# An adaLN block with attention and an expert layer: an earlier copy, b2's parts one step earlier, and unread matmuls on TensorE

**Trace summary.** How to read it: one execution, slowest core, us unless ns; L and a number is a source line. 1 busy time by engine, 2 the same in 40 slices (tenths; PEclk the granted TensorE clock), 3 DMA queues, 4 the chain that set the end, 5 groups by cost and what they waited for, 6 DMA issues and landing times.

```text
span 258.3 us, 5448 instructions
## 1 busy us (share of the span) xinstructions
PE 219.1 (85%) x1799; PEld 147.2 (57%) x1799; DVE 194.9 (75%) x621; ACT 169.8 (66%) x397; POOL 141.9 (55%) x232
## 2 busy tenths in 40 slices
PE   0766696997998888997988987999788999999993
PEld 0335464764665567564665654665434658666783
DVE  1478789859689999899698897797675767755374
ACT  2055766689699898897887977986546780553330
POOL 8603022157588896799757524554828926291620
PEclk9999997579799997999999999999979999999998
DMA  6523789473452443452422610000000000010011
GB/s 165 119 54 120 210 190 239 119 178 82 141 152 82 122 127 82 114 138 82 131 57 81 156 37 1 5 0 5 0 0 3 1 3 21 20 44 0 0 41 42
DMA packets 19474, 20.43 MB, mean 79 GB/s; under 512 B 1399, under 2 KB 17414, under 8 KB 18382
## 3 DMA queue, kind: packets, MB, share of 16 engines
q1 hardware_dynamic: 18758, 19.76, 28.7%
q10 hardware_dynamic: 688, 0.33, 0.4%
HBM read 14.70 MB, written 5.26 MB: 77 GB/s over the span
## 4 chain that ended last, share of the span: by engine, by line
PE 49%; DVE 20%; ACT 18%; issue 9%; DMA 2%; ACTq 0%; DVEq 0%
PE bank L863 11%; ACT msk L547 8%; PE bank L845 7%; DVE nmax L1103 5%; ACT PT L535 4%; PE bank L762 4%; DVE msk L1074 3%; PE bank L932 3%; DMA yt<-in_w_o 2%; PE bank L874 2%; PE bank L741 2%; PE bank L719 2%; DVE nmax L1099 2%; PE bank L808 2%; PE bank L828 2%
## 5 line engine op out<-in xcount | busy, mean ns | idle before, releaser
L481 POOL TENSOR_SCALAR_AFFINE_SELECT PT<-PT 128x256 f32<-128x256 f32 (+1 forms) x96 | 45.3, 485 | 47.6 <-ACT PT L535 46.0
L535 ACT ACTIVATE PT<-bank 128x512 f32<-128x512 f32 x96 | 55.3, 604 | 8.1 <-PE bank L736 5.4
L1103 DVE TENSOR_REDUCE nmax<-bank 128x2 f32<-128x512 f32 x64 | 43.4, 683 | 3.8 <-PE bank L719 3.5
L547 ACT ACTIVATE msk<-w2a,cand 128x512 bf16<-128x512 f32 x59 | 42.0, 719 | 0.0
L453 POOL TENSOR_TENSOR ex<-eul,lg 128x32 f32<-128x32 f32 x4 | 21.7, 5434 | 20.5 <-DVE lg L1165 20.5
L547 ACT ACTIVATE msk<-w1a,cand 128x512 bf16<-128x512 f32 x31 | 22.5, 727 | 9.1 <-DVE cand L1086 9.1
L719 PE MATMUL bank<-Ks,Qs 78*128 78x256 bf16 x128 | 27.5, 299 | 0.0
L741 PE MATMUL bank<-Qs,Ks 80*128 80x256 bf16 x128 | 25.9, 285 | 0.8 <-ACT PT L535 0.4
L762 PE MATMUL bank<-PT,Vx 128*32 128x256 f32 x256 | 21.0, 400 | 4.1 <-ACT nmT L633 4.1
L1099 DVE TENSOR_REDUCE nmax<-bank 128x4 f32<-128x512 f32 x32 | 21.7, 677 | 3.2 <-PE bank L712 3.0
L1074 DVE TENSOR_SCALAR_CACHE_REDUCE msk<-w1a,cand 128x512 bf16<-128x512 f32 x31 | 23.1, 746 | 1.1
(11 more groups left out here) (190 smaller groups left out, 527.4 us busy)
## 6 DMA issues: line engine op xcount, KB each, us to landing
Qs<-parts SPq DMA_DIRECT2D x7, 576.0 KB
Ks<-parts SPq DMA_DIRECT2D x7, 576.0 KB
parts<-part SPq DMA_DIRECT2D x8, 384.0 KB, 2.9
rows_bc<-rows_out SPq DMA_DIRECT2D x8, 192.0 KB, 7.3
x_all<-in_x SPq DMA_DIRECT2D x8, 128.0 KB, 6.3
parts<-part SPq DMA_DIRECT2D x8, 128.0 KB, 3.6
out<-ob SPq DMA_DIRECT2D x3, 256.0 KB, 2.3
Qs<-parts SPq DMA_DIRECT2D x4, 144.0 KB
```

The costliest lines, as they stand in the source:

```text
L481: gp.affine_select(out=v, in_=v, compare_op=ALU.is_ge, fill=0.0, base=0, pattern=[[0, v.shape[1]], [1, P]], channel_multiplier=-1).then_in ...
L535: act.activation(PT[:, e % 2, j], psE[u % 2][:, :], ACT.Exp).then_inc(q["exp_done"], 1)
L547: act.activation(msk[:, col], w[:, :], ACT.Sign, bias=cand[:, col:col + 1].bitcast(F32), scale=-(1.0 - 2.0 ** -24), accum_out=acc[:, col:c ...
L1103: ve.tensor_reduce(nmax[:, b % 2, 1, h:h + 2], bank.rearrange("p (h k) -> p h k", h=2), axis=AX.X, op=ALU.max, negate=True).then_inc(q["ma ...
```

**Starting point.**

- median of 3 runs: 261.29 us (257.47 to 262.03)
- the profiled execution: 260.28 us, span 258.3 us
- mean granted TensorE clock: 0.951
- PE (TensorE matmul) busy: 219.1 us, 85%
- DVE (VectorE) busy: 194.9 us, 75%
- ACT (ScalarE) busy: 169.8 us, 66%
- POOL (GpSimd) busy: 141.9 us, 55%
- chain that ended last: PE 49%, DVE 20%, ACT 18%, issue 9%, DMA 2%

**Computes.**

```python
def reference(x, W_qkv, W_o, W1, b1, W2, b2, ln_gamma, ln_beta, Wr, br, c, wmod):
    # x (8, 256, 128), 16 heads of 8, D_FF 512, 8 experts
    mod = (_silu(c) @ wmod).reshape(8, 6, 1, -1)
    sa, ca, ga, sb, cb, gb = (mod[:, j] for j in range(6))
    ga = (2 * (ga >= 0) - 1) * jnp.maximum(jnp.abs(ga), 0.25)      # gb likewise
    x = x + ga * attn(_layernorm(x) * (1 + ca) + sa, W_qkv, W_o)   # causal softmax with ALiBi slopes
    return x + gb * ffn(_layernorm(x) * (1 + cb) + sb, W1, b1, W2, b2, ln_gamma, ln_beta, Wr, br)

def perturb(w):            # applied to W1, b1, W2, b2 for experts 1 to 7; expert 0 is clean
    s = jnp.sort(jnp.abs(w).ravel())
    k = int(n * 0.1 / 2)
    tier = where(|w| >= s[n - k], -1, where(|w| <= s[k - 1], 1, 0))
    return w + 0.8 * w * tier

def ffn(x, ...):           # the mixture: router probabilities over the experts
    h = layernorm(x) * ln_gamma + ln_beta
    probs = softmax(h @ Wr + br)
    y_e = gelu(x @ W1_e + b1_e) @ W2_e + b2_e
    return sum_e probs_e * y_e
```

**Modification.** Five things. `BIAS_STEP` goes from 32 to 31 and `L_STEP` from 34 to 33, and `b2_masks` moves from step 31 to step 23, so `perturb_b2` runs in step 32 instead of 33. ScalarE copies the turned maxima right behind its sign counts instead of behind the first exponential. From step 5 on, the total comes ahead of `pv` in the steps that turn maxima and behind it in the others (before, it came behind `pv` in all of them). A new function `spare` runs matmuls of 128x128 by 512 columns, bf16, from ones into the bank `psU`, which nothing reads then: nine ahead of the transposes of the weights, four in each of the steps -6 to 4 and two more in each of the steps -3 to 4.

```diff
-ROWS_STEP, VEC_STEP, SIZE_STEP, BIAS_STEP, WO_STEP = -7, -4, 6, 32, 5
+ROWS_STEP, VEC_STEP, SIZE_STEP, BIAS_STEP, WO_STEP = -7, -4, 6, 31, 5
...
-L_STEP = 34
+L_STEP = 33
+B2_MASK_STEP = 23
...
                     sign_count(n, 3, w2a)
                     if alone(n):
                         sign_count(n, 1, w2a)
+                b = batch_at(t, AT_NMT)
+                if b is not None:
+                    act.wait_ge(q["nmT_done"], b + 1)
+                    if b >= 2:
+                        act.wait_ge(mrow_in[b % 2], 16 * (b // 2))
+                    act.activation(nmT[:, b % 2, :], psO[0:2 * NH, 0:S], ACT.Copy).then_inc(q["nmr_done"], 1)
                 b = batch_at(t - 1, AT_T)
...
                 exp_unit(t, 0)
-                b = batch_at(t, AT_NMT)
-                if b is not None:
-                    act.wait_ge(q["nmT_done"], b + 1)
-                    if b >= 2:
-                        act.wait_ge(mrow_in[b % 2], 16 * (b // 2))
-                    act.activation(nmT[:, b % 2, :], psO[0:2 * NH, 0:S], ACT.Copy).then_inc(q["nmr_done"], 1)
                 if t >= B * G:
                     exp_unit(t, 1)
...
             tr(psQ[:, 0:B], c_in[:, :], ident[0:B, 0:B]).then_inc(q["pe_set"], 1)
 
+            ones4 = ones_b[:, :].unsqueeze(1).broadcast_to([P, HG, P])
+
+            def spare(k):
+                for _ in range(k):
+                    mm(psU.rearrange("p (a k) -> p a k", a=HG), ones_b[:, :], ones4, start=True, stop=True)
+
+            pe.wait_ge(q["pool_set"], 1)
+            spare(9)
             pe.wait_ge(q["qkvw_in"], 32)
...
                 if n is not None and t < E_LAG:
                     total(n)
+                    spare(2)
                 s_unit(t, 1)
-                if n is not None and not alone(n) and t >= E_LAG:
+                first = batch_at(t, AT_NMT) is not None
+                if n is not None and first and t >= E_LAG:
                     total(n)
                 pv(t)
-                if n is not None and alone(n) and t >= E_LAG:
+                if n is not None and not first and t >= E_LAG:
                     total(n)
                 s_unit(t, 2)
+                if AT_QK < t < E_LAG:
+                    spare(4)
                 e_unit(t, 2)
...
-                if t == BIAS_STEP - 1:
+                if t == B2_MASK_STEP:
                     b2_masks()
```

**Outcome.** The kernel now needs 3.4% less time.

The changed kernel takes 251.07 us (median; 250.17 to 251.54), the kernel before 260.83 us (257.47 to 262.03) in the same comparison: a ratio of 0.966, 95% interval 0.956 to 0.976. The profiled executions have spans of 248.4 and 258.3 us, mean granted clocks of 0.986 and 0.951.

The account below looks back on a forecast made before the run. It took TensorE's lower clock early, waits for the turned maxima's copy and a wait for b2's tiers as bounds; 4, 2 and 1.5 us sum to 7.5 us, 261.3 - 7.5 = 253.8, predicted 254 us (248.5 to 260.5, 8 times in 10).

Parts of the forecast that it names:

- Step 1, the fill: Fill and first steps: nine unread matmuls may free TensorE's clock about 40 us sooner, worth up to 10 us; net 4 us.
- charged unread matmuls for such a loss: Steps 0 to 4: unread matmuls, six a step at 0.22 us, 6.6 us in all, mostly queued ahead of wanted work.
- Step 2, the turned maxima: Accumulation matmuls wait 4.1 us in seven places for the copy; exponentials behind it take some back: 2 us gained.
- Step 3, b2's parts: Step 34: a transpose's 1.6 us wait for b2's tiers goes, shared with other work: 1.5 us gained.
- counter-case: Fill: clock falls back in gaps, 60 added matmuls run at 0.43 us: 268 us; slower by over 2% given 0.09.

**Why the prediction held, and where its terms were off.**

**The main cause.** The change took the kernel from 260.83 to 251.07 us, 9.8 us. The larger part is the reordering (the earlier copy, the order of the totals, b2's earlier step): without the unread matmuls the changed kernel took 253.56 us, 6.4 us less than the kernel before beside it (259.98 us). The unread matmuls add 2.5 us to that by the medians, or 3.4 us as what 6.4 us leave of 9.8 us (the two comparisons were run apart). Put into the kernel before alone they brought 2.6 us in the median (257.39 us), with one execution at 252.1 us and three at 257.2 to 258.0 us. Which of the 69 unread matmuls bring the gain was not tested.

For places in the kernel this part uses the bisection: the time at which it decides a given bit marks the same point in every kernel (bit 5 falls in step 2, bit 12 in step 9, bit 30 is the last). In the profiled executions the reordering (before against changed without unread matmuls) gave 2.6 us between bits 5 and 12, 0.7 us between bits 12 and 22 and 2.6 us behind bit 30. In the first and the last of these the kernel before had a fall of TensorE's clock to 1.2 GHz for 3.4 us (at 65.6 and 188.4 us) that the other had not. Each is worth at most 1.7 us, an estimate: the same two score matmuls take 0.43 us at the lower clock and 0.22 us at the higher, so 3.4 us hold 1.7 us of work. The rest is waiting that went.

The unread matmuls act through the clock: the profiled execution before ran at 1.2 GHz for some 64 us (until 38.2 us, then 13.7 us, three times 3.4 us and 1.6 us at the end), the changed kernel without unread matmuls for 54 us, and the changed kernel for 14 us (until 7.1 us, then 6.8 us). But that sum alone does not set the time: the kernel with 54 us had a span of 252.0 us, the kernel before with the unread matmuls alone had only 29 us and a span of 255.9 us. It counts where the clock is low, and which waits stand beside it.

**Step 1, the fill: mechanism right, size too large (4 us forecast, 2.5 to 3.4 us measured).** The prediction read the low clock off durations (0.43 us for two score matmuls that take 0.22 us later) where the profile's clock column read 1.00, and said that nine unread matmuls in the wait for the weights would free the clock some 40 us sooner. It came free 31 us sooner, at 7.1 instead of 38.2 us (not near 55 us, which was its second release). Bit 5 was decided at 32.3 us, 5.3 us sooner than before and 4.7 us sooner than in the changed kernel without unread matmuls. Of the 4.7 us, 2.1 us went back in the next seven bits, 33.2 us against 31.1 us. The prediction charged unread matmuls for such a loss; 16 of them stand behind bit 5. But the same 16 stood in three kernels that kept 2.4 GHz throughout these seven bits, and these took no more than 29.8 us (the kernel before with the unread matmuls alone), 30.5 us (the changed one with the totals put back) and 31.7 us (with copy and totals put back). What the changed kernel had there is a wait for the transfer of the first turned maxima, which the prediction did not see. The chain of waits of the kernel after, and TensorE's wait in it:

```profile
39.68 0.38 ACT nmT L597
40.07 0.02 issue
40.08 4.45 DMA Qs<-nmT
44.53 0.05 issue
44.58 0.59 PE bank L745 x4
```

```profile
44.58 0.59 PE L745 MATMUL bank<-Qs,Ks 80*128 80x128 bf16 x4 [1.98 <-DMA Qs<-nmT]
```

Behind it, at 44.6 us, the clock fell for 6.8 us. In all four kernels with an early release (5.8 to 8.0 us) these scores began at 44.6 to 45.0 us, wherever bit 5 had been (32.3 to 34.3 us), against 48.3 us in the kernel before: by then 3.7 of the 5.3 us are left. How the rest of the loss splits between the wait and the fall was not measured. Nor is the early release certain: of six profiled kernels with the nine matmuls four had it at 5.8 to 8.0 us, two only at 15.8 and 18.4 us, and those two decided bit 5 at 37.5 and 39.4 us, no sooner to speak of than the 37.6 us of the kernel before. In the one with 18.4 us the weights came late and left TensorE 1.66 us idle behind the nine; in the other there was no such wait, TensorE was busy without a gap from 3.0 to 11.2 us, and why the clock stayed low is open. The Trainium skill, "TensorE: Matmul & The Clock Gate", Part 1, puts the direction of this so: "the default state is throttled, and activity releases the throttle." By that, the unread matmuls count as activity though nobody reads them; the trace agrees, with its release at 7.1 us, and in two of the six it came 9 to 11 us later.

**Step 2, the turned maxima: the wait went, but less of it comes off the time than was said, and a term was missing.** The prediction said that TensorE's 4.1 us of waiting for the copy would go and half of it, 2 us, come off the time. The wait went to 0.6 us. Where two kernels can be compared at the same clock, from bit 12 to bit 22, 2.2 us of this waiting cost 0.7 us (52.8 us before against 52.1 us in the changed kernel without unread matmuls, both with 3.4 us at 1.2 GHz; 52.1 us with copy and totals put back against 51.4 us with the totals alone, both at 2.4 GHz): a third and not a half, which makes 1.3 us of the 4.1 us (an estimate from that stretch). With the copy alone put back behind the first exponential the median was 253.1 us, 2.0 us more, but its executions (248.9, 252.0, 254.2, 254.7 us) lie on both sides of the changed kernel's, so this does not confirm the 2 us. The prediction left out that a total now runs ahead of the accumulation (`pv`) in the same steps. That fills the same wait: with the copy alone put back TensorE waited 1.9 us for it, with copy and totals both put back 4.6 us. With both the kernel took 254.8 us, 3.7 us more than with neither, and all four executions (252.8 to 259.8 us) lie above the changed kernel's; with the totals alone 252.0 us, within the scatter. In one of the executions with both put back the clock fell at 138.7 us for 13.7 us, which cost about 5 us; the copy's wait there was only 0.16 us, and the kernel before had that same wait at that place and no fall, so the fall is not shown to be its doing. In the kernel before the clock did fall as a wait of 1.05 us for the copy ended (65.6 us), but two other kernels with a wait of 0.9 to 1.1 us at the same place kept 2.4 GHz. How much of the 3.7 us is this pair's, and how much the chance of the clock's release and falls, four executions do not settle.

**Step 3, b2's parts: 1.5 us forecast, 1.0 us shown, 2.6 us in the profiled pair.** The transpose's wait of 1.6 us for b2's parts went, and one of 0.6 us for the attention output's copy. With b2 alone put back both waits were there again and the stretch behind the last bit took 30.3 us instead of 29.3 us. The kernel before took 31.9 us there, with the same two waits and a fall of the clock at 188.4 us, at their end, for 3.4 us: 1.0 us goes with the waits and 1.6 us with the fall. The median with b2 put back, 251.06 us, is that of the changed kernel; 1.0 us lies below what these medians resolve.

**The sum, and the other side.** Forecast were 7.5 us less and 254 us, measured 9.8 us less and 251.07 us. The forecast is near because two errors go against each other: the fill was sized 0.6 to 1.5 us too high, the reordering 2.9 to 3.8 us too low (2 + 1.5 us against 6.4 to 7.3 us). Left out were the order of the totals and the two falls of the clock, at 65.6 and 188.4 us, that went with the waits; whether copy and totals (3.7 us) and b2's parts (at most 1.0 us) leave something of the 6.4 us over is open. The counter-case was that the clock falls back in the gaps of the fill, the added matmuls run at half speed, and the kernel takes 268 us; its own terms, 261.3 + 13 us less the 3.5 us of the other two changes, give 270.8 us. Neither came: the two profiled executions with a late release had spans of 255.9 and 258.0 us.

**What to carry to other kernels.**

Where TensorE may be working at 1.2 GHz, read that from the durations of one and the same instruction at two places. Price a short wait of TensorE at less than its length (2.2 us of waiting cost 0.7 us here), and keep apart from it what the clock may do behind it: a fall of 3.4 us added 1.6 us behind the last bit, one of 13.7 us added 5 us, and each came in some kernels and not in others with the same waits. Unread matmuls helped here where TensorE would have sat idle anyway; a lead won in the fill can be lost again at the next transfer that is not sooner. With executions that differ by several microseconds, split the trace at milestones that all kernels share, and compare stretches with the same clock.

**What the runs showed of the hardware that was not expected.**

The clock fell behind waits far shorter than the falls themselves: in the kernel before at 65.6 us, behind waits of TensorE of 0.57 and 1.05 us, when TensorE had been busy for 2.6 of the 4 us from 61 us on. It did not fall behind others as long: with b2 put back, the wait of 1.6 us in step 34 left it at 2.4 GHz. Most falls lasted 3.4 us; two of the eight profiled kernels had one of 13.7 us behind the fill, and one at 138.7 us, through which TensorE was busy for 13.3 of 13.6 us and still had the lower clock. The nine matmuls, started at about 3 us each time, freed the clock at any time between 5.8 and 18.4 us; with copy and totals put back TensorE was busy without a gap from 3.0 to 11.2 us, and the clock came free at 15.8 us.
